# Attention over row tiles: two projections of the next tile around the weighted sums, and its input splits inside the softmax chain

### What is the reference?

```python
qr = heads(sr @ Wq_r.T + bq_r); qi = heads(si @ Wq_i.T + bq_i)     # 8 heads of 64
kr = heads(sr @ Wk_r.T + bk_r); ki = heads(si @ Wk_i.T + bk_i)
vr = heads(sr @ Wv_r.T + bv_r); vi = heads(si @ Wv_i.T + bv_i)
ar = einsum('bhnd,bhmd->bhnm', qr, kr) + einsum('bhnd,bhmd->bhnm', qi, ki)
ai = einsum('bhnd,bhmd->bhnm', qi, kr) - einsum('bhnd,bhmd->bhnm', qr, ki)
w = softmax(sqrt(ar ** 2 + ai ** 2 + 1e-08) * HD ** (-0.5), axis=-1)
out_r = einsum('bhnm,bhmd->bhnd', w, vr); out_i = einsum('bhnm,bhmd->bhnd', w, vi)
```

### What does the change do?

TensorE issues projection (0, 0) of the next tile in front of the weighted sums and projection (0, 1) behind them; ScalarE evicts them at the same places of its order. VectorE splits the next tile's first input between the subtraction of the maximum and the normalisation of the weights, and the second input after the last transposes. The last tile leaves the loops of TensorE and ScalarE and has code of its own.

```diff
-            pe.wait_ge(consts_set, CONSTS)
-            with pe.Fori(0, ROW_TILES) as tile:
+            def begin(tile, m):
+                if m == 0:
+                    pe.wait_ge(s_split, 2 * tile + 1)
+                pe.wait_ge(mat_split, m + 1)
+                project(tile, 0, m)
+
+            def attend(tile, more):
                 for et in range(DK):
                     for m in range(4):
-                        if et == 0 and m % 2 == 0:
-                            pe.wait_ge(s_split, 2 * tile + m // 2 + 1)
+                        if et == 0 and m < 2:
+                            continue
+                        if et == 0 and m == 2:
+                            pe.wait_ge(s_split, 2 * tile + 2)
...
+                if more:
+                    begin(tile + 1, 0)
                 for h in range(HEADS):
                     weigh(tile, h)
+                if more:
+                    begin(tile + 1, 1)
...
+            for m in range(2):
+                begin(0, m)
+            with pe.Fori(0, ROW_TILES - 1) as tile:
+                attend(tile, True)
+            attend(ROW_TILES - 1, False)
...
-            with act.Fori(0, ROW_TILES) as tile:
+            def attend(tile, more):
                 for et in range(DK):
                     for m in range(4):
-                        read_qk(tile, et, m)
+                        if et or m >= 2:
+                            read_qk(tile, et, m)
...
                 for g in range(1, SETS):
                     read_v(tile, 1, g)
+                if more:
+                    read_qk(tile + 1, 0, 0)
                 for h in range(HEADS):
                     read_o(tile, h)
+                if more:
+                    read_qk(tile + 1, 0, 1)
+
+            for m in range(2):
+                read_qk(0, 0, m)
+            with act.Fori(0, ROW_TILES - 1) as tile:
+                attend(tile, True)
+            attend(ROW_TILES - 1, False)
...
-            def attend(tile):
+            def attend(tile, more):
                 for h in range(HEADS):
                     keep_own_row(tile, h)
-                softmax(tile)
+                magnitudes(tile)
+                less_maximum(tile)
+                if more:
+                    split_s(tile + 1, 0)
+                weights(tile)
                 for half in range(2):
                     spread_weights(tile, half)
                     for pair in range(2 * half, 2 * half + 2):
                         turn(tile, pair)
+                if more:
+                    split_s(tile + 1, 1)
...
             with dve.Fori(0, ROW_TILES - 1) as tile:
-                attend(tile)
-                for c in range(2):
-                    split_s(tile + 1, c)
-            attend(ROW_TILES - 1)
+                attend(tile, True)
+            attend(ROW_TILES - 1, False)
```

More of the change, by code:

```diff
@@ L650, in weigh @@
                 last.then_inc(o_done, 1)
-            pe.sem_inc(scores_done, QK_PLACES)
-            pe.sem_inc(bank_full, FILLS)
-            pe.sem_inc(o_done, 4)
-            pe.wait_ge(consts_set, CONSTS)
-            with pe.Fori(0, ROW_TILES) as tile:
+            def begin(tile, m):
[4 more added lines that the diff above has]
+            def attend(tile, more):
                 for et in range(DK):
                     for m in range(4):
-                        if et == 0 and m % 2 == 0:
-                            pe.wait_ge(s_split, 2 * tile + m // 2 + 1)
+                        if et == 0 and m < 2:
+                            continue
+                        if et == 0 and m == 2:
+                            pe.wait_ge(s_split, 2 * tile + 2)
                         if et == 0:
@@ L672, in _ @@
                             score(tile, 2 * (DK - 1) + g)
+                if more:
+                    begin(tile + 1, 0)
                 for h in range(HEADS):
                     weigh(tile, h)
+                if more:
+                    begin(tile + 1, 1)
+            pe.sem_inc(scores_done, QK_PLACES)
+            pe.sem_inc(bank_full, FILLS)
+            pe.sem_inc(o_done, 4)
+            for m in range(2):
[3 more added lines that the diff above has]
+            attend(ROW_TILES - 1, False)
         @block.scalar
@@ L789, in _, with step, magnitudes, less_maximum @@
             SOFT_STEPS = 4
[L791 to L794, removed]
+            def step(tile, n, instruction):
+                instruction.then_inc(soft, 1)
+                dve.wait_ge(soft, SOFT_STEPS * tile + n)
+            def magnitudes(tile):
                 sc = scores[:].rearrange("p h g c m -> p (h g) c m")
                 dve.wait_ge(scores_kept, HEADS * (tile + 1))
-                step(1, dve.tensor_tensor(scores[:], scores[:], scores[:], ALU.mult))
+                step(tile, 1, dve.tensor_tensor(scores[:], scores[:], scores[:], ALU.mult))
                 dve.tensor_tensor(mag[:], sc[:, :, 0, :], sc[:, :, 1, :], ALU.add).then_inc(mag2_done, 1)
+            def less_maximum(tile):
                 dve.wait_ge(mag_done, tile + 1)
-                step(2, dve.tensor_reduce(top[:], mag[:], AX.X, ALU.max))
+                step(tile, 2, dve.tensor_reduce(top[:], mag[:], AX.X, ALU.max))
                 dve.tensor_tensor(mag[:], mag[:], top[:].unsqueeze(2).broadcast_to([P, HG, N]),
                                   ALU.subtract).then_inc(mag_less, 1)
+            def weights(tile):
                 dve.wait_ge(exp_done, tile + 1)
-                step(3, dve.tensor_reduce(total[:], mag[:], AX.X, ALU.add))
-                step(4, dve.reciprocal(total[:], total[:]))
+                step(tile, 3, dve.tensor_reduce(total[:], mag[:], AX.X, ALU.add))
+                step(tile, 4, dve.reciprocal(total[:], total[:]))
                 dve.tensor_tensor(mag[:], mag[:], total[:].unsqueeze(2).broadcast_to([P, HG, N]),
```

### What did one profiled run look like?

One profiled execution on the slowest core, in us unless ns is written; L12 is line 12 of the kernel. 1 busy time (PEld: TensorE's weight loads), 2 busy tenths in 40 slices (PEclk: granted clock), 3 DMA queues, 4 the chain that ended last, 5 costly groups with the idle time before them and its releaser, 6 DMA issues. The chain is left out here.

```text
span 3078.4 us, 37724 instructions
## 1 busy us (share of the span) xinstructions
PE 2854.0 (93%) x14416; PEld 2322.2 (75%) x14416; DVE 1189.2 (39%) x1195; ACT 918.0 (30%) x1247; POOL 904.4 (29%) x629
## 2 busy tenths in 40 slices
PE   8999999999999999999789999999699898995597
PEld 6888878788888888888567777777588686774475
DVE  4323346533422103000122333333355288789516
ACT  2000011100312102000065655555332154545423
POOL 5555546665455545444430000000031000000010
PEclk9999999999999999999899999999899999998798
DMA  5222234422534324222321111110299655453200
GB/s 185 75 69 75 68 106 141 166 85 68 181 134 169 131 97 159 75 68 75 106 64 55 55 55 55 55 55 27 80 308 303 238 197 184 171 196 118 75 7 28
DMA packets 145271, 350.63 MB, mean 114 GB/s; under 512 B 14642, under 2 KB 51506, under 8 KB 131507
## 3 DMA queue, kind: packets, MB, share of 16 engines
q1 hardware_dynamic: 122882, 255.48, 26.0%
q10 hardware_dynamic: 19008, 85.99, 7.0%
q0 software_dynamic: 3328, 8.46, 0.8%
HBM read 242.92 MB, written 108.01 MB: 114 GB/s over the span
## 5 line engine op out<-in xcount | busy, mean ns | idle before, releaser
L220 PE MATMUL ps<-mov_hi,w_hi 128*128 128x512 f32 x2176 | 674.7, 391 | 19.5 <-DVE mov_lo L354 12.9
L220 PE MATMUL ps<-mov_hi,w_lo 128*128 128x512 f32 x2176 | 671.6, 390 | 0.0
L220 PE MATMUL ps<-mov_lo,w_hi 128*128 128x512 f32 x2176 | 671.4, 390 | 0.0
L196 POOL TENSOR_TENSOR w_hi<-w_stage,zeros 128x512 fp32r<-128x512 f32 x272 | 381.6, 1403 | 667.7 <-PE ps L220 504.4
L220 PEld LDWEIGHTS ps<-mov_hi,w_hi 128*128 128x128 f32 x2176 | 408.9, 188 | 109.8 <-issue 12.6
L220 PEld LDWEIGHTS ps<-mov_lo,w_hi 128*128 128x128 f32 x2176 | 409.5, 188 | 85.5
L220 PEld LDWEIGHTS ps<-mov_hi,w_lo 128*128 128x128 f32 x2176 | 409.3, 188 | 85.4
L199 POOL TENSOR_TENSOR w_lo<-w_stage,w_hi 128x512 fp32r<-128x512 f32 x272 | 425.1, 1563 | 21.3
L270 ACT ACTIVATE out_sb<-ps,bias_cols 128x1024 f32<-128x1024 f32 x68 | 76.0, 1118 | 1083.5 <-PE ps L220 1083.4
L1256 PE MATMUL ri_banks<-int_hi,a_parts 128*128 128x512 f32 x1024 | 331.6, 403 | 36.8 <-DMA a_parts<-attn_scratch 22.0
L881 POOL DMA_DIRECT2D int_stage<-in_int_w x16 | 10.7, 667 | 875.7 <-DVE o_lo L996 662.1
(11 more groups left out here) (227 smaller groups left out, 3983.3 us busy)
## 6 DMA issues: line engine op xcount, KB each, us to landing
w_stage<-in_w_enc SPq DMA_DIRECT2D x272, 256.0 KB, 3.0
a_parts<-attn_scratch SPq DMA_DIRECT2D x64, 1024.0 KB, 5.3
u_scratch<-out_sb ACTq DMA_DIRECT2D x68, 512.0 KB, 2.6
attn_scratch<-attn_sb ACTq DMA_DIRECT2D x32, 1024.0 KB, 6.6
load_sb<-u_scratch SPq DMA_DIRECT2D x32, 512.0 KB, 5.3
h_scratch<-load_sb ACTq DMA_DIRECT2D x32, 512.0 KB, 5.0
load_sb<-h_scratch SPq DMA_DIRECT2D x32, 512.0 KB, 4.7
o_scratch<-o_sb SPq DMA_DIRECT2D x64, 256.0 KB, 2.0
```

The costliest lines, as they stand in the source:

```text
L196: pool.tensor_tensor(w[0][:, q, :], w_stage[:, q, :], zeros[:], ALU.add) \
L220: last = pe.matmul(ps[:, j, half * HALF:(half + 1) * HALF], w[wp][:, q, kk * P:(kk + 1) * P], mov[mp][:, k, half * HALF:(half + 1) * HALF] ...
```

### What were the times without the change?

| What | Before |
|---|---|
| time, median of 3 runs | 3079.88 us (3079.56 to 3081.3) |
| the profiled execution's own time | 3080.22 us |
| its span | 3078.4 us |
| TensorE matmul busy (PE) | 2854.0 us, 93% of the span |
| VectorE, ScalarE busy | 1189.2 us, 918.0 us |
| mean granted TensorE clock | 0.971 |
| start of ScalarE's reads of successive value banks in one tile | 1772.77, 1775.49, 1778.21 us |
| one eviction of half a projection bank by ScalarE (64x512) | 684 ns |

### What happened to the run time?

The kernel now needs 0.69% less time.

The changed kernel takes 3058.52 us (median of 4 runs, 3056.35 to 3061.48) against 3079.99 us before (4 runs too): 21.5 us less, a ratio of 0.9931 with a 95% interval of 0.9918 to 0.9944. Run again later beside the experiments it took 3059.04 us against 3076.66 us, a ratio of 0.9941 (0.9924 to 0.9957). The profiled execution took 3061.48 us with a span of 3059.6 us and a mean granted clock of 0.969.

A forecast was written before the change was run, and what follows sets the result against it. TensorE was taken to set the pace in the attention stage, stopping only at tile ends; 18.3 us gained from two waits less 2.1 us for ScalarE's eviction gave 16.2 us net, so 3063.7 us, range 3057 to 3073 us.

The forecast's parts named there:

- The two waits are worth 12.2 us plus 7/8 of 7.0 us: TensorE at attention's tile boundaries: waits for the first input's split and ScalarE's last value read vanish, 18.3 us gained.
- The split delays the weights by 1.8 us, and that is hidden: Softmax chain: VectorE idles only 2.02 us, the remaining 1.8 us delay the weights, hidden as sums start near 1789.0.
- The second split is hidden behind projection 1: During the weighted sums: second split ends 9.9 us into them, TensorE wants it at 10.9 us, so no wait.
- ScalarE gives back 0.3 us a boundary: Before the first weighted sum: evicting projection 0 makes ScalarE about 0.3 us later, 7 x 0.3 = 2.1 us lost.
- The rival of a slower kernel: Tile boundaries: late weights and eviction bind, second split comes late, 3.4 us lost against 2.6 gained, about 3085 us; slower 0.04.

The follow-up runs named there:

- the second comparison: The changed kernel run again beside the experiments, against the kernel before on the same chip: 3059.04 us against 3076.66 us, ratio 0.9941.

### Why was the prediction right?

The forecast was 3063.7 us with a range of 3057 to 3073 us and a chance of 0.86 for a faster kernel; measured were 3058.52 us. The mechanism was right. Its gain and its loss were both taken too small, and three smaller terms were not in it.

**The main cause.** In each of seven boundaries between tiles TensorE, which sets the pace, no longer waits for the next tile's first input to be split. With VectorE's split moved into the softmax chain and nothing else changed, the kernel took 3064.66 us against 3076.66 us: 12.0 us of the 17.6 us that the whole change gained on the same chip. Of the other 5.6 us some 4.1 us are from the projection in front of the weighted sums, which covers ScalarE's read of the last value bank: a tile took 80.83 us without it and 80.24 us with it, seven times. About 1.4 us are from the start of the first tile (see the sum).

**"The two waits are worth 12.2 us plus 7/8 of 7.0 us."** The forecast took these sums from the idle time of TensorE's matmuls, 1.75 us a boundary for the split and 0.87 us for the last value bank. This step was right in kind and too small. Moving the split alone saved 2.03 us a tile. The projection in front of the sums, with ScalarE's read of it put behind them so that it blocked nothing, saved another 80.83 - 79.72 = 1.11 us: 3.14 us a boundary in place of 2.62 us. The idle time of the weight loads tells it better: 1.93 and 1.27 us before the same two starts. The likely reason, which no run measured by itself: in an unbroken stream the record of a 128x512 matmul lasts 0.39 us and the next one starts 0.23 us after it (those at 1783.89 and 1784.12 in the changed kernel), so the last 0.16 us of each are hidden; at a stop they are not, and the list of waits counts them as work. For two stops that would be some 0.3 us, an estimate. The Trainium skill, "TensorE: Matmul & The Clock Gate", section "Step-by-step: what each phase is for", says that the drain of one matmul overlaps the fill of the next and that an isolated matmul cannot hide it; the trace agrees as far as it goes, since the saving exceeds the idle time of the matmuls by 0.52 us for two waits.

**"The split delays the weights by 1.8 us, and that is hidden."** Right. In the changed kernel the sum behind the exponential comes 1.7 us after it, and the transposes of the first two pairs of heads end 1.2 us before the weighted sums start. The forecast even asked for too much, since the first sums need only the first pair. That is why, with the split moved alone and no projection as cover, the sums did not start later either.

**"The second split is hidden behind projection 1."** Right: no wait for it is left in the trace. Projection 1 did not move in the order of the work; it stands right behind the sums now because projection 0, which stood between them, went in front. One projection as cover was enough where there had been two.

**"ScalarE gives back 0.3 us a boundary."** Right in kind, too small. Before the change the first weighted sum was read at 1788.46, 1.29 us after the sums' first weight load at 1787.17:

```profile
1788.46 1.49 ACT L723 ACTIVATE o_sb<-ps_x,v_bias 128x512 f32<-128x512 f32 x2 [1.50 <-PE ps_x L646]
```

It is read 1.91 us after that load now (1786.03 against 1784.12), 0.6 us later and not 0.3 us, because the eviction of projection 0 starts 0.5 us after the sums do (1784.62). The third sum's weight loads idle 0.73 us where 0.23 us had been usual. With that eviction put behind the sums, a tile took 79.72 us in place of 80.24 us and the kernel 3053.88 us in place of 3059.04 us, so this term was 0.5 us a boundary.

**The sum.** 3.14 - 0.50 = 2.64 us a boundary, 18.5 us over seven, where the forecast had 16.2 us. The attention took 697.33 us in the first trace of before and 680.02 us in that of the change, 17.3 us less. That is the seven boundaries; less about 1.2 us, in which the first tile's matmuls ran at the lower clock, 1.2 GHz; less 1.3 us at the end of the last tile, which were 0.3 us in a second trace of the changed kernel; plus 1.4 us at the start of the first tile, where ScalarE's load of a function table no longer stands in TensorE's way. The rows for the clock and for this load are shown below, under the hardware. The other 4 us of the 21.5 us are not from the change as far as these runs show: the stages outside the attention differ by up to 6 us between traces, also for kernels with the same order of work, and the second comparison gave 17.6 us. What makes those stages drift stays open; it wasn't tried.

So part of the near hit is luck. The waits were taken 3.6 us too low and the eviction 1.4 us too low, which has the other sign, and the three terms left out take away 1.1 us together: only so did the 16.2 us of the forecast come near the 17.3 us of the traces.

**The rival of a slower kernel**, at about 3085 us, needed the delayed weights, the eviction and the second split to bind together. Only the eviction did.

### What carries over to other kernels?

Where one engine sets the pace and stops only at a tile's border, look for another engine's idle time further up that fits the blocking work: here 2.0 us of VectorE's wait for the exponential took half of a 3.8 us split, and the slack of the weights hid the rest. Size a stop of TensorE by the idle time of its weight loads, not of its matmuls: here the two said 3.20 and 2.62 us a boundary, and 3.14 us were saved. When work of the next tile is put in front of a loop that alternates between two buffers, do its eviction later: in front of the first buffer's eviction it cost 0.5 us a tile here, and nothing needed the result that early.

### What did the runs show of the hardware?

The first tile's matmuls lost time to the clock. The busy times by stretch show it: in each kernel the first line is the first four projections of the first tile, the second the 12 us from the fifth projection on (columns: stretch, its length, busy time and instructions of PE, PEld, DVE, ACT, POOL, granted clock, DMA share, GB/s). Before:

```profile
1535.50:1558.00 22.50, 13.72 (x48) 10.47 (x48) 15.25 (x13) 10.73 (x9) 18.84 (x13) 0.80 0.84 268
1558.00:1570.00 12.00, 11.95 (x75) 9.44 (x76) 0.85 (x2) 11.72 (x18) 8.95 (x11) 0.88 0.15 24
```

After:

```profile
1536.30:1557.50 21.20, 14.21 (x49) 10.85 (x49) 14.25 (x13) 9.54 (x8) 17.54 (x13) 0.82 0.79 266
1557.50:1569.50 12.00, 11.80 (x69) 9.23 (x70) 1.84 (x3) 11.76 (x17) 9.36 (x9) 0.78 0.30 62
```

The mean of 0.88 became 0.78, so more of the stretch ran at 1.2 GHz and less at 2.4 GHz, after a stretch in which TensorE had been busy for 13.72 of 22.50 us and for 14.21 of 21.20 us. The other kernels with the moved split showed 0.75 to 0.80 there, the one with only the peeled loops 0.87. The price was about 1.2 us, once: from the fifth projection to the first weighted sums the changed kernel took 66.41 us, 2.84 us more than a later tile (63.57 us), and the kernel before 63.50 us, 1.61 us more than a later tile (61.89 us). Why the clock rose later wasn't tried.

The first four projections themselves took 1.3 us less, and here the rows show a cause. In the kernel before, a table load of 1.28 us stands in front of ScalarE's first eviction, and TensorE waits 7.72 us for a bank:

```profile
1555.29 1.28 ACT L701 ACT_TABLE_LOAD   x1
1556.58 1.38 ACT L701 ACTIVATE q_cat<-banks,qk_bias 64x512 f32<-64x512 f32 x2
...
1558.01 0.79 PE L609 MATMUL banks<-sr_hi,qkv_hi 128*128 128x512 f32 x1 [7.72 <-ACT q_cat L701]
```

In the changed kernel, where ScalarE's first two reads stand ahead of its loop, the load comes only behind six evictions, and the wait is 6.21 us:

```profile
1556.08 1.36 ACT L718 ACTIVATE q_cat<-banks,qk_bias 64x512 f32<-64x512 f32 x2
...
1557.49 0.79 PE L609 MATMUL banks<-sr_hi,qkv_hi 128*128 128x512 f32 x1 [6.21 <-ACT q_cat L718]
...
1560.25 1.28 ACT L718 ACT_TABLE_LOAD   x1
```

The three kernels with all of ScalarE's reads inside the loop needed 22.3 to 22.5 us for these projections, the three traces with the first two ahead of it 20.9 to 21.2 us. No run moved these reads alone.

Last, the weight loads of the weighted sums come twice for each matmul instruction of the program, 64 for the 32 of a tile. Sixteen of them take 1.86 us and one 0.19 us, so they start 0.11 us apart; by that spacing the 64 of a tile take at least some 7.1 us, an estimate, whatever the waits.
